# K blocks placed by small transfers, context loaded ahead of x, filler transposes behind the first chunk

**Trace summary.** How to read it: one execution, slowest core, us unless ns; L and a number is a source line. 1 busy time by engine, 2 the same in 40 slices (tenths; PEclk the granted TensorE clock), 3 DMA queues, 4 the chain that set the end, 5 groups by cost and what they waited for, 6 DMA issues and landing times.

```text
span 115.5 us, 1930 instructions; the slowest of 8 cores (113.4 to 115.5 us)
## 1 busy us (share of the span) xinstructions
PE 104.7 (91%) x680; PEld 85.6 (74%) x680; DVE 75.0 (65%) x134; ACT 63.0 (55%) x185; POOL 63.0 (55%) x62
## 2 busy tenths in 40 slices
PE   4936899999999789789899899999999999999991
PEld 4925899998999679688868786858885786555460
DVE  0073657959569999599878985999304737766031
ACT  4024739359997935996999599997211003003000
POOL 7722299740439920657897889949999020030000
PEclk9997559999999999999999999999999999999999
DMA  2899999995838099800008999900000000020222
GB/s 54 200 301 287 325 320 298 321 346 166 307 79 321 9 285 255 341 27 0 6 0 308 196 252 373 329 4 0 3 0 0 6 0 0 0 91 0 91 91 91
DMA packets 6233, 17.56 MB, mean 152 GB/s; under 512 B 592, under 2 KB 1104, under 8 KB 6224
## 3 DMA queue, kind: packets, MB, share of 16 engines
q1 hardware_dynamic: 5184, 15.34, 43.1%
q0 software_dynamic: 1040, 2.10, 6.1%
HBM read 15.34 MB, written 1.05 MB: 142 GB/s over the span
## 4 chain that ended last, share of the span: by engine, by line
PE 51%; DVE 18%; ACT 14%; DMA 7%; issue 7%; SPq 1%; DVEq 0%
PE bank L851 19%; PE bank L883 11%; DMA kvx_raw<-kvx 7%; DVE qy L632 7%; ACT pr L516 6%; PE bank L744 5%; PE bank L755 4%; PE bank L821 4%; DVE kpk L605 3%; ACT kpk L499 3%; ACT wq_s L485 3%; PE bank L833 3%; PE bank L806 2%; DVE nb L640 2%; PE bank L769 2%
## 5 line engine op out<-in xcount | busy, mean ns | idle before, releaser
L784 PE MATMUL bank<-xt,wq_s 128*128 128x256 f32 x192 | 26.1, 287 | 1.5 <-DVE qy L632 1.3
L784 PEld LDWEIGHTS bank<-xt,wq_s 128*128 128x128 f32 x192 | 24.0, 191 | 3.1 <-DVE qy L632 1.8
L516 ACT ACTIVATE pr<-bank,nb 128x128 f32<-128x128 f32 x64 | 22.9, 413 | 5.6 <-DVE nb L640 5.6
L440 POOL TENSOR_TENSOR pr<-pr,rsum 128x512 f32<-128x512 f32 x16 | 18.1, 1139 | 9.2 <-DVE rsum L647 9.2
L851 PE MATMUL bank<-wo_a,qy 128*128 128x512 f32 x60 | 16.3, 403 | 0.3 <-issue 0.3
L516 ACT ACTIVATION_READ_ACCUMULATOR pr<-bank,nb 128x1 f32 x64 | 16.2, 253 | 0.0
L428 POOL TENSOR_TENSOR wq_s<-raw,wq_s 128x512 fp32r<-128x512 f32 (+1 forms) x6 | 10.4, 1749 | 8.3 <-ACT wq_s L485 8.3
L883 PE MATMUL bank<-ffn_s,xnt 128*128 128x512 f16 (+2 forms) x80 | 14.4, 337 | 0.0
L851 PEld LDWEIGHTS bank<-wo_a,qy 128*128 128x128 f32 x60 | 10.6, 188 | 2.6 <-issue 0.5
L485 ACT ACTIVATE kvx_s<-kvx_raw 128x768 fp32r<-128x768 f32 (+2 forms) x9 | 7.0, 774 | 10.1 <-DMA kvx_raw<-kvx 9.9
L883 PEld LDWEIGHTS bank<-ffn_s,xnt 128*128 128x128 f16 x80 | 7.1, 98 | 6.8 <-issue 0.5
(11 more groups left out here) (59 smaller groups left out, 173.2 us busy)
## 6 DMA issues: line engine op xcount, KB each, us to landing
raw<-wq SPq DMA_DIRECT2D x8, 512.0 KB, 14.8
raw<-wo SPq DMA_DIRECT2D x8, 512.0 KB, 6.9
kvx_raw<-kvx SPq DMA_DIRECT2D x7, 384.0 KB, 10.2
ffn_s<-ffn_w POOLq DMA_DIRECT2D x1, 2048.0 KB, 13.1
x_raw<-x SPq DMA_DIRECT2D x2, 512.0 KB, 8.1
x<-x SPq DMA_DIRECT2D x2, 512.0 KB, 7.2
out<-x SPq DMA_DIRECT2D x3, 256.0 KB, 2.0
bo_s<-bo SPq DMA_DIRECT2D x1, 512.0 KB, 5.0
```

The lines of the kernel that those rows point to most:

```text
L440: pool.tensor_tensor(pr[n % PR][:, :, :], pr[n % PR][:, :, :], rsum[n % 2][:, :].unsqueeze(2).broadcast_to([P, U4, P]), ALU.mult).then_inc ...
L516: last = act.activation(pr[n % PR][:, u, :], score[n % AHEAD][:, u * P:(u + 1) * P], ACT.Exp, bias=nb[n % AHEAD][:, u:u + 1], accum_out=su ...
L784: last = pe.matmul(q_bank[j][g][:, 0:TOK], wq_s[j][:, k // 2, w_part, k % 2, g * P:(g + 1) * P], xt[:, k, x_part, :], start=k == 0 and (w_ ...
```

**Old kernel.**

- median of 3 runs (lowest to highest): 116.8 us (116.68 to 117.17)
- the profiled execution's own time: 117.27 us
- span of its slowest core; all cores: 115.5 us; 113.4 to 115.5 us
- PE busy (share of the span): 104.7 us (91%)
- DVE / ACT / POOL busy: 75.0 / 63.0 / 63.0 us
- mean granted TensorE clock: 0.970 on the slowest core, 1.000 on the fastest (core 2, 113.4 us)
- K pieces on DVE (32 rows) / K copies / q pieces (64 rows): 0.48 / 0.42 / 0.48 us each
- first FFN matmul starts at: 97.0 us
- DMA: 17.56 MB, mean 152 GB/s

**Reference program.**

```python
def reference(x, ctx, Wq, bq, Wk, bk, Wv, bv, Wo, bo, ffn_kernel, ffn_scale):   # x, ctx: (16, 128, 1024)
    h = layernorm(x)                                   # eps 1e-5, no affine
    Q = (h @ Wq + bq).reshape(B, S, 8, 4, 32).transpose(0, 2, 3, 1, 4)
    K = (ctx @ Wk + bk).reshape(B, S, 8, 32).transpose(0, 2, 1, 3)
    V = (ctx @ Wv + bv).reshape(B, S, 8, 32).transpose(0, 2, 1, 3)
    w = softmax(einsum('bhgqd,bhkd->bhgqk', Q, K) / sqrt(32))
    y = einsum('bhgqk,bhkd->bhgqd', w, V)
    x = x + y.transpose(0, 3, 1, 2, 4).reshape(B, S, 1024) @ Wo + bo
    h = layernorm(x)
    h = concatenate([h[..., :819], -4.0 * h[..., 819:]], -1)
    return x + ffn_scale * (h @ ffn_kernel)
```

**Modification.** K is now split at full height: ACT writes the high part and DVE the low part of all 128 rows into `k_split`, one instruction each per half j, where there were four each that wrote straight into the blocks, and two copies on DVE. Twelve small SP transfers per half (32 rows each) then place the blocks in `kpk`. For q of half j=1, DVE writes the low part at full height into `q_low`, and two transfers per group move its halves across the rows. The first three K/V loads go ahead of x. PE runs 16 warm-up transposes in place of 24, and 28 more behind chunk 0. All five order tables are new; among other things the FFN weights are now loaded after the last `normalise` and an `add_bo`. Of the tables only the places named here are shown.

```diff
-N_WARM = 24
+N_WARM = 16
+N_FILL = 28
 SP_STEPS = (
-    ("load_x", 0), ("load_raw", 0), ("load_raw", 1), ("load_raw", 2), ("load_raw", 3), ("load_raw", 4),
-    ("load_raw", 5), ("load_x", 1), ("load_raw", 6), ("load_raw", 7), ("load_raw", 9), ("load_cols",),
...
+    ("load_raw", 0), ("load_raw", 1), ("load_raw", 2), ("load_x", 0), ("load_raw", 3), ("load_raw", 4),
+    ("load_raw", 5), ("load_x", 1), ("load_raw", 6), ("load_raw", 7), ("load_raw", 9), ("load_raw", 8),
+    ("load_cols",), ("load_raw", 10), ("load_raw", 11), ("load_raw", 12), ("load_raw", 13), ("load_raw", 14),
+    ("load_raw", 15), ("spread_k", 0), ("load_raw", 16), ("load_raw", 17), ("load_raw", 18), ("spread_k", 1),
+    ("load_raw", 19), ("load_raw", 20), ("load_raw", 21), ("load_raw", 22), ("move_q", 0), ("move_q", 1),
+    ("load_raw", 23), ("move_q", 2), ("move_q", 3), ("load_raw", 24), ("load_bo",), ("load_x2", 0),
...
 POOL_STEPS = (
-    ("load_ffn",), ("normalise", 7), ("normalise", 8), ("split_lo", 20, 0, 2), ("normalise", 9),
...
+    ("normalise", 13), ("normalise", 14), ("normalise", 15), ("add_bo", 0), ("load_ffn",),
...
 PE_STEPS = (
+    ("kv_chunk", 5), ("kv_chunk", 6), ("transpose_x", 1), ("kv_chunk", 7), ("q_steps", 0, 1, 0, 1),
...
@@ -241,6 +242,8 @@
     rstd_q = [const(f"rstd_q{i}", [P, 1], F32) for i in range(2)]
     rstd_inh = [const(f"rstd_inh{i}", [P, 1], F32) for i in range(2)]
     nb = [const(f"nb{i}", [P, U4], F32) for i in range(AHEAD)]
+    q_low = [const(f"q_low{i}", [P, TOK], F32R) for i in range(2)]
+    k_split = [at(f"k_split{j}", [P, 2, TOK], F32R, r) for j, r in enumerate((R_PT, cursor[0] - 2 * KB))]
     sums = [const(f"sums{i}", [P, U4], F32) for i in range(2)]
     rsum = [const(f"rsum{i}", [P, U4], F32) for i in range(2)]
     assert cursor[0] <= nc.sbuf_usable_end, (cursor[0], nc.sbuf_usable_end)
@@ -264,8 +267,10 @@
     const_loaded, bo_loaded, ffn_loaded = sem("const_loaded"), sem("bo_loaded"), sem("ffn_loaded")
     const_made, k_zeroed = sem("const_made"), sem("k_zeroed")
     raw_hi, raw_lo_dve, raw_lo_pool = sem("raw_hi"), sem("raw_lo_dve"), sem("raw_lo_pool")
-    kv_done, k_hi, k_ready, v_ready = sem("kv_done"), sem("k_hi"), sem("k_ready"), sem("v_ready")
+    kv_done, k_hi, v_ready = sem("kv_done"), sem("k_hi"), sem("v_ready")
     k_low = sem("k_low")
+    k_spread = [sem(f"k_spread{j}") for j in range(J)]
+    q_moved = [sem(f"q_moved{g}") for g in range(G)]
     ln_stat, ln_var, ln_ve, ln_rstd, ln_scale = (
         sem("ln_stat"), sem("ln_var"), sem("ln_ve"), sem("ln_rstd"), sem("ln_scale"))
     xn_ready, xt_done, xt_hi, xt_ready = sem("xn_ready"), sem("xt_done"), sem("xt_hi"), sem("xt_ready")
@@ -281,6 +286,7 @@
     ffn_done, out_ready = sem("ffn_done"), sem("out_ready")
 
     N_CONST_MADE = 6
+    N_SPREAD = 3 * U4
 
     def raw_part(i, part):
 
@@ -332,10 +338,6 @@
 
         return slice(tile * 2 * HD, (tile + 1) * 2 * HD), slice((1 - tile) * 2 * HD, (2 - tile) * 2 * HD)
 
-    def k_block(u, j, part):
-
-        return kpk[j][u * HD:(u + 1) * HD, :, u // 2, part, u % 2, :]
-
     def q_count(j, g):
         return j * G + g + 1
 
@@ -363,6 +365,29 @@
                     src = wq[RAW_CHUNKS[i][1], RAW_CHUNKS[i][2]] if i < C_WO else wo[RAW_CHUNKS[i][1]]
                     sp.dma_start(raw[u % RAW][:, :], src).then_inc(raw_loaded[u % RAW], 16)
 
+            def spread_k(j):
+
+
+
+                sp.wait_ge(k_zeroed, j + 1)
+                sp.wait_ge(k_hi, j + 1)
+                sp.wait_ge(k_low, j + 1)
+                for u in range(U4):
+                    own = slice(u * HD, (u + 1) * HD)
+                    low = slice((u + 2) % U4 * HD, ((u + 2) % U4 + 1) * HD)
+                    for rows, part in ((own, HI), (low, HI), (own, LO)):
+                        sp.dma_start(kpk[j][rows, :, u // 2, part, u % 2, :].bitcast(F32),
+                                     k_split[j][own, part, :].rearrange("p (b k) -> p b k", b=NB).bitcast(F32)
+                                     ).then_inc(k_spread[j], 16)
+
+            def move_q(g):
+
+                sp.wait_ge(q_ready, q_count(1, g))
+                for tile in range(2):
+                    own, other = half(tile)
+                    sp.dma_start(qy[other, 1, g, tile, :].bitcast(F32),
+                                 q_low[g % 2][own, :].bitcast(F32)).then_inc(q_moved[g], 16)
+
             def load_bo():
 
                 sp.wait_ge(q_done, G)
@@ -385,6 +410,10 @@
                     load_cols()
                 elif step == "load_raw":
                     load_raw(*i)
+                elif step == "spread_k":
+                    spread_k(*i)
+                elif step == "move_q":
+                    move_q(*i)
                 elif step == "load_bo":
                     load_bo()
                 elif step == "load_x2":
@@ -492,12 +521,9 @@
 
             def k_out(j):
                 act.wait_ge(kv_done, j + 1)
-                act.wait_ge(k_zeroed, j + 1)
                 act.wait_ge(const_loaded, 16)
-                for u in range(U4):
-                    rows = slice(u * HD, (u + 1) * HD)
-                    act.activation(k_block(u, j, HI), k_bank[j][rows, 0:TOK].rearrange("p (b k) -> p b k", b=NB),
-                                   ACT.Identity, bias=cols_s[rows, C_BK + j:C_BK + j + 1]).then_inc(k_hi, 1)
+                act.activation(k_split[j][:, HI, :], k_bank[j][:, 0:TOK], ACT.Identity,
+                               bias=cols_s[:, C_BK + j:C_BK + j + 1]).then_inc(k_hi, 1)
 
             def q_out(j, g):
 
@@ -599,23 +625,10 @@
 
             def k_out(j):
                 dve.wait_ge(const_loaded, 16)
-                for u in range(U4):
-                    rows = slice(u * HD, (u + 1) * HD)
-                    dve.wait_ge(k_hi, U4 * j + u + 1)
-                    dve.scalar_tensor_tensor(
-                        out=k_block(u, j, LO), in0=k_bank[j][rows, 0:TOK].rearrange("p (b k) -> p b k", b=NB),
-                        scalar=cols_s[rows, C_BK + j:C_BK + j + 1], in1=k_block(u, j, HI).bitcast(F32),
-                        op0=ALU.add, op1=ALU.subtract).then_inc(k_low, 1)
-
-            def k_copy(j):
-
-                dve.wait_ge(k_hi, U4 * (j + 1))
-                for tile in range(2):
-                    own, other = half(tile)
-                    last = dve.tensor_copy(
-                        kpk[j][other, :, tile, HI, :, :].rearrange("p b s k -> p b (s k)"),
-                        kpk[j][own, :, tile, HI, :, :].rearrange("p b s k -> p b (s k)"))
-                last.then_inc(k_ready, 1)
+                dve.wait_ge(k_hi, j + 1)
+                dve.scalar_tensor_tensor(
+                    out=k_split[j][:, LO, :], in0=k_bank[j][:, 0:TOK], scalar=cols_s[:, C_BK + j:C_BK + j + 1],
+                    in1=k_split[j][:, HI, :].bitcast(F32), op0=ALU.add, op1=ALU.subtract).then_inc(k_low, 1)
 
             def v_out(b):
                 dve.wait_ge(const_loaded, 16)
@@ -627,6 +640,15 @@
 
                 dve.wait_ge(q_hi, q_count(j, g))
                 m = j * G + g
+                if j == 1:
+                    if g < 2:
+                        dve.wait_ge(k_spread[1], 16 * N_SPREAD)
+                    else:
+                        dve.wait_ge(q_moved[g - 2], 2 * 16)
+                    dve.scalar_tensor_tensor(
+                        out=q_low[g % 2][:, :], in0=q_bank[j][g][:, 0:TOK], scalar=bq_d[:, m:m + 1],
+                        in1=qy[:, j, g, 0, :].bitcast(F32), op0=ALU.add, op1=ALU.subtract).then_inc(q_ready, 1)
+                    return
                 for tile in range(2):
                     own, other = half(tile)
                     last = dve.scalar_tensor_tensor(
@@ -712,8 +734,6 @@
                     v_out(*i)
                 elif step == "q_out":
                     q_out(*i)
-                elif step == "k_copy":
-                    k_copy(*i)
                 elif step == "row_max":
                     row_max(*i)
                 elif step == "recip":
@@ -735,6 +755,12 @@
 
         @block.tensor
         def _(pe):
+
+            def warm(n):
+
+
+                for _ in range(n):
+                    pe.transpose(x_t[1][:, 0:P], ident[:, :], ident[:, :])
 
             def kv_chunk(k):
 
@@ -758,6 +784,8 @@
                                          stop=k == KC - 1 and (c_part, w_part) == TERMS[-1])
                     if k == KC - 1:
                         last.then_inc(kv_done, 1)
+                if k == 0:
+                    warm(N_FILL)
 
             def transpose_x(b):
                 pe.wait_ge(xn_ready, b + 1)
@@ -791,12 +819,14 @@
             def scores(n):
 
                 b, j, g = UNITS[n]
-                pe.wait_ge(q_ready, q_count(j, g))
+                if j == 0:
+                    pe.wait_ge(q_ready, q_count(j, g))
+                elif b == 0:
+                    pe.wait_ge(q_moved[g], 2 * 16)
                 if (b, g) == (0, 0):
-                    pe.wait_ge(k_low, U4 * (j + 1))
```

(93 more changed lines are left out.)

**Outcome.** Change in run time: +1.4%.

The changed kernel is slower: 1.0145 times the time before, with a 95% interval of 1.0091 to 1.020, about 118.7 us against 117.0 us. The ratio rests on its executions of 118.45 and 118.86 us. The loss may thus be larger than 1.45%.

The account below looks back on a forecast made before the run. The prediction took PE, busy for 104.7 of 115.5 us, to set the end. From 116.8 us it took off 1.5 (clock), 0.5 (start) and 0.8 (holes) and added 0.4 (latency): 114.4 us, range 112.7 to 116.4 us.

Parts of the forecast that it names:

- The transfers: The small transfers, for which no row has a price, were to give 0.4 us back by their latency.
- The front: Before 18.08 us on PE: 1.5 us won by the full clock, 0.5 us by an earlier start on the slowest core.
- The clock part: Filler transposes stand in PE's early hole; the clock, 0.66 from 10 to 20 us, recovers, for 1.5 us.
- The middle: Between 28 and 66 us DVE is about 6.5 us less busy; of PE's holes 0.8 us is won.
- The sum: 116.8 - 1.5 - 0.5 - 0.8 + 0.4 = 114.4 us.
- The way to a slower kernel: FFN weights, issued at about 87 us, make the FFN wait some 3 us: about 118.8 us; slower given 0.10.

**Why the prediction was wrong.**

The forecast was 114.4 us, faster with a chance of 0.83. The kernel became 1.45% slower (about 118.7 us). The main cause is the placing of K by 24 small transfers issued one after the other by SyncE. With K alone written by the engines again, the kernel took 114.86 us, 0.987 times the kernel before, against 1.0145 with the transfers: they cost 2.75%, 3.2 us (2.1 to 4.3 us by the two intervals).

- **The transfers were priced at 0.4 us, as latency; they cost 3.2 us.** This is the step that failed: the forecast took what the transfers cost to be their latency alone, and had no term for their issue. A transfer landed after 2.4 us in the median, but its issue held SyncE's queue for 0.60 us (median; 0.73 us on average), and twelve in a row held it for 9.0 us. PE of the slowest core then waited 2.3 us for K, 1.9 us for a low q whose buffer was tied to the last K transfer, and 1.0 us for weights whose load stood behind the transfers. With two weight loads issued ahead of the first twelve transfers and nothing else changed, the kernel took 117.03 us, 0.999 times before by the ratio and 1.004 times by the medians: 1.2 to 1.8 of the 3.2 us, about half, were loads held up behind the transfers in SyncE's queue. With half of the transfers issued by ScalarE it took 117.32 us, 1.0057 times before: the issue of a half ended after 4.6 us, but on three of eight cores slower landing (5.9 to 6.1 us for the last transfer) brought K as late as from one queue. Both together gave executions from 115.73 to 118.78 us, which settles nothing on whether transfers could be made as cheap as the engines.
  The Trainium skill, "DMA: Bandwidth & Descriptors", section "Issuing engines are not separate DMA queues", says that DMAs of all issuing engines run on the same 16 DMA engines, and that issuing from several saves only the sequencer's time, which is usually small beside the DMA. The trace agrees with the first half: with the same order of loads, K landed after 1.9 to 2.2 us in the median from one queue and after 3.2 to 4.5 us from two. The second agrees for one transfer, 0.60 us of issue beside 2.4 us to landing, but twelve issues in series took 9.0 us, more than the landing of any of them (7.1 us at most), and the end of that series is what PE waited for.
- **The front (context loads ahead of x, filler transposes) was priced at 2.0 us (1.5 for the clock, 0.5 for the earlier start); it gave none.** The clock part happened: the granted clock of 10 to 20 us rose from 0.66 to 1.00. But the front alone, in the kernel before, took 117.38 us, 1.0108 times before; 0.9 us of this loss lie outside every core's span, with an open cause, and the slowest span was 114.85 us on average against 114.65 us. Taking the front out of the kernel with K on the engines gave 0.981 instead of 0.987. The size had been read off the slowest core of one execution (clock 0.970, 115.5 us). On a core at full clock, x now came later, and PE waited 1.15 us for it and began q at the same 24.40 us; with K on the engines two cores waited 1.7 us for x, began q at 27.0 us and were the slowest. Besides, the slowest core of the changed kernel lost clock in the middle: 0.83 between 40 and 50 us, where nine matmuls took 1.71 us; another core took 1.23 us for them behind a wait of the same 2.28 us, so the wait alone isn't the cause.
- **The middle (PE's holes before 66 us, smaller by DVE's relief) was priced at 0.8 us; the moved q and the new orders are worth 2.2 us.** The direction was right and the size too small; the mechanism is shown only in part. With the K transfers and the front undone, and only the moved low q and the later orders left, the kernel took 114.34 us, 0.981 times before (0.976 to 0.986). Of PE's waits of 2.2 us for q parts, 0.8 us or less were left, and 0.8 us of waits for probabilities were gone, but a new wait of 0.8 to 2.1 us for the low part of wq stood beside them, so that most of the gain can't be read off a wait. The moved q uses small transfers too: eight in all, with no load waiting behind them for long, and PE waited for them on one core of the changed kernel alone, 0.3 us. How much of the gain is q and how much the orders was not tried apart.
- **The sum.** 3.2 us for the transfers, less 2.2 us for the middle, and 0.6% (0.7 us) lost to the front as the difference of 0.987 and 0.981 has it, whose intervals overlap, make +1.7 us, the measured 1.45% of 117 us. The three are differences of the same ratios and add up by construction, so the sum checks nothing. Each has an interval of half a per cent or more.
- **The way to a slower kernel that the prediction named was the wrong one.** The FFN weights were feared to come too late, for a time of about 118.8 us. Their load was issued at 85.8 us and landed 8.6 us later, not 13.1 us; the FFN began at 99.0 us and never waited for them. That the kernel took about 118.7 us, close to this figure, is luck.

DVE's relief of 6.5 us came out as computed (75.0 to 68.5 us busy), but work taken from an engine counts only if what replaces it doesn't stand in front of something else.

**What to carry to other kernels.**

Price a small transfer twice: by its landing, and by its issue, times the number in a row; then list every load that stands behind it. Before replacing ten engine instructions of 0.42 to 0.48 us by twelve transfers of 0.60 us of issue, ask which of the two queues the critical loads use. Read a gain for the slowest core from many cores and executions: a clock loss that one core of one execution shows is not worth its full size in the median.
